# Forty single rows a block in place of 36 on SyncE's fetch in the second phase of a two-layer graph kernel

**Profiler page.** The page is one execution under the profiler, slowest core; times in us unless marked ns, Lnnn a source line. Parts: engine busy times, 40 slices in busy tenths (PEclk is TensorE's granted clock), DMA queues, the critical chain, the costliest instruction groups (busy, mean ns, idle before and its releaser), DMA issues.

```text
span 3872.7 us, 77582 instructions
## 1 busy us (share of the span) xinstructions
PE 3311.1 (85%) x15262; PEld 1711.5 (44%) x15531; DVE 3002.2 (78%) x6733; ACT 1433.7 (37%) x4020; POOL 2899.3 (75%) x3075
## 2 busy tenths in 40 slices
PE   4366764699999999996668999999999999999955
PEld 3254543344444444442423444444444444444434
DVE  6578887788888888886657788888888888888855
ACT  5345554333333333333553333333333333333321
POOL 7777777777777777777767777777777777777776
PEclk8666665799999999998879999999999999999977
DMA  7465334434334444443534444444444444444457
GB/s 206 128 171 163 121 124 126 122 113 126 114 114 127 114 113 127 113 123 122 140 108 118 121 129 126 119 137 119 136 123 128 130 121 131 125 122 133 114 156 196
DMA packets 295496, 503.28 MB, mean 130 GB/s; under 512 B 70564, under 2 KB 212644, under 8 KB 270180
## 3 DMA queue, kind: packets, MB, share of 16 engines
q1 hardware_dynamic: 184068, 294.22, 22.7%
q0 software_dynamic: 97888, 200.72, 22.1%
q10 hardware_dynamic: 13056, 3.37, 0.8%
HBM read 260.17 MB, written 237.86 MB: 129 GB/s over the span
## 4 chain that ended last, share of the span: by engine, by line
ACTq 28%; PE 20%; DMA 12%; issue 11%; DVE 8%; POOL 8%; DVEq 5%; ACT 5%; SPq 1%; POOLq 0%
ACTq L737 20%; DMA G<-h_tab,SRC 8%; ACTq L752 7%; POOL G L642 5%; DVEq L979 5%; DMA G<-feat_tab,SRC 4%; POOL U L642 3%; PE pM L1260 3%; PE pM L1261 3%; PE pM L1262 3%; PE pH L1234 3%; DVE S L985 3%; ACT pT L778 2%; ACT pM L778 2%; DVE S L982 2%
## 5 line engine op out<-in xcount | busy, mean ns | idle before, releaser
L642 POOL DMA_INDIRECT G<-h_tab,SRC x1410 | 1330.4, 944 | 445.1 <-issue 285.6
L642 POOL DMA_INDIRECT G<-feat_tab,SRC x1365 | 1294.5, 948 | 419.0 <-issue 270.9
L778 ACT ACTIVATE pM<-G,EW 128x128 f32<-128x128 f32 x1440 | 533.3, 371 | 1106.6 <-issue 806.8
L1063 DVE TENSOR_SCALAR CP<-pH,kcode 128x1024 bf16<-128x1024 bf16 x1225 | 912.8, 745 | 3.2 <-PE pM L1262 0.4
L778 ACT ACTIVATE pT<-G,EW 128x128 f32<-128x128 f32 x1335 | 491.9, 370 | 877.4 <-issue 605.2
L1063 DVE TENSOR_SCALAR U<-pR,kcode 128x1024 bf16<-128x1024 bf16 x735 | 548.0, 746 | 9.0 <-PE pM L1262 2.9
L1260 PE MATMUL pC<-CP,A 128*128 128x512 bf16 x1246 | 473.4, 380 | 9.1 <-DVE CP L1063 7.6
L1261 PE MATMUL pC<-CP,A 128*128 128x512 bf16 x1248 | 474.1, 380 | 4.3 <-DVE CP L1063 2.9
L1234 PE MATMUL pH<-CP 128*128 128x98 bf16 x1563 | 299.0, 359 | 183.6 <-DVE CP L1001 181.6
L1260 PE MATMUL pM<-CP,A 128*128 128x512 bf16 x1150 | 436.7, 380 | 8.9 <-DVE CP L1063 7.2
L1261 PE MATMUL pM<-CP,A 128*128 128x512 bf16 x1152 | 437.3, 380 | 1.4
(11 more groups left out here) (203 smaller groups left out, 4097.7 us busy)
## 6 DMA issues: line engine op xcount, KB each, us to landing
scan<-S SPq DMA_DIRECT2D x97, 1032.0 KB
scan<-S SPq DMA_DIRECT2D x97, 1024.0 KB
GP<-h_tab SPq DMA_DIRECT2D x3456, 0.5 KB
GA<-h_tab ACTq DMA_DIRECT2D x3328, 0.5 KB
GA<-feat_tab ACTq DMA_DIRECT2D x3200, 0.5 KB
GP<-feat_tab SPq DMA_DIRECT2D x3200, 0.5 KB
G<-h_tab,SRC POOLq DMA_INDIRECT x1410
G<-feat_tab,SRC POOLq DMA_INDIRECT x1365
```

The source lines that it names most:

```text
L642: pool.indirect_dma_start(out=dst, out_offset=None, in_=table, in_offset=bass.IndirectOffsetOnAxis(ap=idx, axis=0)).then_inc(s, 16)
L778: act.activation(scaled(t), v, ACT.Copy, scale=EW[:, t:t + 1]).then_inc(s_mul, 1)
L1063: dve.tensor_scalar(HOT[phase][:, k % NHOT, :], sources(phase).bitcast(BF16), kcode[:, j:j + 1], None, ALU.is_equal).then_inc(s_o2, 1)
```

**Old kernel.**

| | before |
|---|---|
| median of three runs | 3875.26 us (3873.83 to 3875.42) |
| profiled execution, its own time | 3874.44 us |
| span of the profile | 3872.7 us |
| PE / DVE / ACT / POOL busy | 3311.1 / 3002.2 / 1433.7 / 2899.3 us |
| gathers from `h_tab` (second phase) | 1410 |
| single rows from `h_tab`: SyncE / ScalarE | 3456 / 3328 |

**Task.**

```python
h = jnp.maximum(_layernorm(x), 0.0)
w = edge_weight / jnp.maximum(segment_sum(edge_weight, dst), EPS)[dst]
feat = relu(h @ W_pool + b_pool)
neigh = segment_max(feat[src] * w[:, None], dst)        # first phase: gather, maximum
rst = h @ W1_self + neigh @ W1_neigh + b1
h1 = relu(rst / jnp.maximum(norm(rst), EPS))
neigh2 = segment_sum(h1[src] * w[:, None], dst) / deg   # second phase: gather, sum
out = x + relu(h1 @ W2_self + neigh2 @ W2_neigh + b2)
```

**Patch.**

`PACE` of the second phase is 40 rows a block in place of 36; the first phase keeps its numbers. All that follows is derived from it: SyncE fills 30 tiles instead of 27 in the second phase (96 blocks x 40 rows = 30 x 128), these steps leave GpSimd's list, so that it makes 1407 gathers instead of 1410, and the steps that use SyncE's tiles lie at other places.

```diff
-PACE = [[28 if phase == 0 and 7 <= b < 37 else 36 for b in range(NB)] for phase in range(2)]
+PACE = [[(28 if 7 <= b < 37 else 36) if phase == 0 else 40 for b in range(NB)] for phase in range(2)]
 DUE = [[sum(pace[:b]) for b in range(NB + 1)] for pace in PACE]
```

**Effect.** Run time went up by 1.2%.

| | before | 40 rows |
|---|---|---|
| median | 3875.6 us (6 runs, 3873.83 to 3877.79) | 3921.72 us (6 runs, 3918.84 to 3924.3) |
| ratio, 95% interval | | 1.0119 [1.0106, 1.0132] |
| profiled execution / span | 3874.44 / 3872.7 us | 3919.11 / 3917.4 us |
| first and last L541 store of the second phase | 2001.2 / 3736.8 us | 2001.3 / 3776.1 us |

The change costs 46 us. Both programs start the second phase's stores at the same moment, so all of it arises behind that.

A forecast was written before the change was run, and what follows sets the result against it. The prediction took SyncE to become the slowest engine in the second phase: 45 us of excess, less 18 us of lag, less 4 us for the gathers, gives about +23 us: 3898 us, range 3870 to 3930 us.

The forecast's parts named there:

- SyncE's excess over the phase: Second phase: SyncE slowest by about 0.5 us a block, over about 88 blocks 45 us.
- three gathers fewer: Second phase, GpSimd's list: three gathers of about 1.24 us dropped, saving 3.7 us or 0.1% if nothing else moved.
- That GpSimd set the pace before: Second phase before: GpSimd idles never over 0.3 us between gathers, so issues one in about 1.24 us without real wait.
- SyncE's time a block of 16.7 us before: Second phase, 36 rows: block of about 17.9 us less 1.15 us waiting for DVE at the store leaves some 16.7 us.
- waits at a tile's start: SyncE's queue: the same every time, so counted as row cost; 26.3 us in one of their two rows.
- Four rows for 1.7 us: SyncE, second phase: four more rows at 0.42 us each make 18.4 us a block against 17.9.
- Less 18 us of lag: Rows issued ahead and three store buffers let SyncE lag 15 to 20 us before ScalarE waits; 18 us subtracted.
- The way to the other side: Tile-start waits are slack or rows cost under 0.42 us; SyncE stays within its block: 3872 us; within 0.2%, chance 0.31.

**Why the prediction was right about the cause and wrong about the size.**

The prediction was 3898 us, in a range of 3870 to 3930 us; measured were 3921.7 us, against 3875.6 us before. The range held the time; the forecast loss of 23 us is half of the measured 46 us. Between the two spans 44.7 us were to be explained:

| term | prediction | traces |
|---|---|---|
| SyncE's excess over the phase | +45 us (0.5 us a block) | +62.7 us at the 96th block's store (0.65 us a block) |
| what comes back | -18 us (lag that the buffers take) | -23.4 us (SyncE has no rows for the last two blocks) |
| behind the last L541 store | none | +5.4 us |
| three gathers fewer | -4 us | 0 |
| sum | +23 us | +44.7 us |

So the step that failed in size is SyncE's excess, with the gathers' 4 us beside it. The lag's term is right in size by luck: -23.4 and +5.4 us make -18.0 us, from causes that the prediction did not have.

**The cause, shown.** In the second phase SyncE issues single rows, and before the change a block of 16 steps took 17.9 us. SyncE needed 16.68 us for its 36 rows, the loads of their addresses and its stores, and 18.51 us for 40 rows. From then on SyncE's own instruction time sets the pace: its waits at the scan stores fell from 89.5 to 1.2 us over 1400 us, and the block grew to 18.58 us. Keeping 36 rows and only making SyncE load addresses again cost 1.63%, more than the change's 1.19%. Keeping the 40 rows but taking them from fixed nodes, without address loads and registers, brought SyncE back to 16.73 us and the loss to 0.14%. With 38 rows SyncE needed 17.73 us and nothing was lost (3880.5 us against 3882.9 us, ratio 0.9993).

**That GpSimd set the pace before, so that three gathers fewer could save 3.7 us: a fair reading, without effect.** GpSimd never idled over 0.3 us before, in the stretch from 2200 to 3600 us; after, it waited for ScalarE up to 4.3 us, so fewer gathers bought nothing. Nor was a gain seen when the rows came from fixed nodes and SyncE was within its block again: 6 us were lost with the same three gathers fewer. No run shows the saving.

**SyncE's time a block of 16.7 us before: right (16.68).** The prediction counted the profile's waits at a tile's start as row cost, and that holds: the gap there is 2.3 us, as at every other load of 32 addresses. "DMA: Bandwidth & Descriptors" of the Trainium skill, section "Latency and other measured facts", gives a floor of about 600 ns for such a load. The trace agrees: the shortest load of 32 registers took 2.0 us, and with the gaps around it 2.3 us are lost.

**Four rows for 1.7 us, SyncE 0.5 us over its block, 45 us over the phase: the step that failed, mis-sized.** They cost 1.83 us: 0.94 us of issuing, 0.41 us of gaps, and 0.50 us more at the start of blocks, where the added loads of addresses stood. The prediction took its 0.42 us a row from two blocks in which no load stood at the start; such a start takes 4.2 us, a load in mid-block 2.3 us. With 0.07 us of waiting that was left, the block grew by 0.65 us, and the 96th block's store was 62.7 us late, not 45.

**"Less 18 us of lag", the excess that the buffers absorb: wrong in its idea.** The prediction took the slack before ScalarE waits for rows as time that is never paid. ScalarE did start to wait for rows only at 2720 us, some 500 us into the excess. But the phase ends when SyncE has issued its last rows and all its stores, as the gathers of the node stage need every store; slack in between postpones and forgives nothing. With four tiles of buffer for the rows and a later use of all but the last, ScalarE's waits for rows from 2200 to 3600 us vanished, VectorE ran 30.6 us ahead of the 96th block's store instead of 23.0 us, and still the same 23.4 us came back, as in all five kernels in which SyncE set the pace; the kernel took 3932 us. They come back because SyncE has no rows to issue in the last two blocks, where it used to wait: 62.7 - 23.4 = 39.3 us at the last L541 store. Another 5.4 us arise behind it: the scan's very last store landed 5.9 us after its issue instead of 1.9 us, in a row of stores that were issued together, and GpSimd waited 21.5 instead of 6.5 us before its first gather of the scan. That makes the 44.7 us between the spans.

**The way to the other side,** that rows cost less at the margin or that the waits at a tile's start are slack, so that SyncE stays within its block, did not happen at 40 rows: they cost more, 0.46 us each, and the waits were the loads' time. At 38 rows SyncE does stay within its block.

**What to carry to other kernels.**

Before giving an issuing engine more work, add up its time per stage without waits, loads of addresses and slow issues behind large DMAs among it, and compare it with the stage's period: here 16.7 of 17.9 us left room for two rows, and not for four. "DMA: Bandwidth & Descriptors" of the Trainium skill, section "Issuing engines are not separate DMA queues", says that issuing from several engines saves only the time to initiate a DMA, usually small beside the DMA. Here that time, 0.35 us a row of 512 bytes, gaps included, times 40, is 14.1 of the 18.5 us of SyncE's work in a block, and so the larger part of what bounds the kernel. And a late engine whose last stores a later stage must wait for pays its lag at the end, however deep the buffers are between, less only the time that its own list leaves free there.

**What the runs showed of the hardware that was not expected.**

- An issue of a single row takes 0.23 us, but the first four rows of a block, behind the scan store and the other large DMAs, took longer: their excess, 1.06 us a block before the change, makes up nearly all of the slow issuing. Behind a scan store, a store of own projections and a load of a node tile a single issue took up to 5.8 us with the change, and at most 1.2 us before. Moving the address load away from this place shifted part of the delay to the rows.
- Without address loads and registers SyncE could issue faster, but the issues themselves became slower: 13.98 us for 40 rows a block against 10.32 us, with single issues of up to 14 us. In the 43 blocks without other large DMAs the 40 rows took 13.3 us in the median, gaps included, or 0.33 us a row. So taking instructions away from the issuing engine brought less than their time.
- Keeping 32 address registers in use, to save the loads of 2.3 us, cost 0.07 us more in each gap between two rows, 2.7 us a block in all. With 0.4 us of slower issuing that gave back nearly all of the 3.3 us a block that the saved loads were worth.
